# Routing tokens to experts: no groups routed inside the convolution loop, 14 of 16 tiles chosen in its last pass

**Profile.** How to read it: one execution, slowest core, us unless ns; L and a number is a source line. 1 busy time by engine, 2 the same in 40 slices (tenths; PEclk the granted TensorE clock), 3 DMA queues, 4 the chain that set the end, 5 groups by cost and what they waited for, 6 DMA issues and landing times. The chain is left out here.

```text
span 2202.9 us, 28187 instructions
## 1 busy us (share of the span) xinstructions
PE 1967.4 (89%) x10217; PEld 1469.8 (67%) x10218; DVE 1145.3 (52%) x1717; ACT 782.7 (36%) x1340; POOL 439.7 (20%) x378
## 2 busy tenths in 40 slices
PE   2788888889689999999979989897699999999996
PEld 2333333333478888888857877676589898789875
DVE  4777787776332323233246586766444444444442
ACT  2366666667421212121122332222333233333331
POOL 3112222100000000000017756462210202220211
PEclk7799999999799999999989999898799999999998
DMA  6333233330110100000037977673342424442431
GB/s 188 63 68 64 59 64 75 62 62 2 58 58 0 57 0 17 41 0 19 19 98 197 237 201 196 167 203 122 124 111 103 117 72 130 130 128 72 132 92 20
DMA packets 90756, 199.84 MB, mean 91 GB/s; under 512 B 16632, under 2 KB 26968, under 8 KB 90616
## 3 DMA queue, kind: packets, MB, share of 16 engines
q1 hardware_dynamic: 80072, 176.88, 28.9%
q0 software_dynamic: 8960, 18.89, 4.5%
q10 hardware_dynamic: 1584, 2.36, 0.5%
HBM read 151.14 MB, written 23.33 MB: 79 GB/s over the span
## 5 line engine op out<-in xcount | busy, mean ns | idle before, releaser
L360 ACT ACTIVATE a_weights<-a_score_ps 128x512 f32<-128x512 f32 x468 | 254.1, 595 | 162.3 <-PE a_score_ps L615 153.7
L445 DVE TENSOR_REDUCE a_maxima<-a_ring 128x2 f32<-128x1024 f32 x256 | 300.4, 1219 | 20.1 <-PE a_ring L587 20.1
L1665 PE MATMUL c_y<-c_toeplitz,c_kv_hi 128*128 128x512 f32 (+2 forms) x768 | 223.7, 373 | 3.3 <-ACT c_v_t L1446 1.3
L961 DVE TENSOR_TENSOR f_inter<-f_silu,f_gu_ps 128x512 f32<-128x512 f32 x64 | 44.0, 688 | 320.3 <-ACT f_silu L880 320.3
L2049 DVE TENSOR_TENSOR e_inter<-e_silu,e_unit 128x320 f32<-128x320 f32 (+1 forms) x88 | 50.9, 578 | 270.3 <-PE e_unit L2119 209.8
L880 ACT ACTIVATE f_silu<-f_gu_ps 128x512 f32<-128x512 f32 x64 | 38.3, 598 | 378.6 <-PE f_gu_ps L1003 378.6
L2119 PE MATMUL e_unit<-e_x_hi,e_gu_hi 128*128 (+1 forms) x704 | 158.9, 348 | 11.2 <-issue 8.7
L1665 PEld LDWEIGHTS c_y<-c_toeplitz,c_kv_hi 128*128 128x128 f32 x768 | 142.5, 200 | 37.3 <-issue 10.6
L1499 POOL TENSOR_TENSOR c_kv<-c_v_t,r_raw 128x512 f32<-128x512 f32 x128 | 142.5, 1124 | 121.5 <-PE c_y L1669 115.0
L1971 POOL DMA_INDIRECT out<-e_y,r_add_rows x40 | 62.9, 1573 | 514.1 <-DVE e_y L2066 504.9
L2119 PE MATMUL e_unit<-e_x_hi,e_gu_lo 128*128 (+1 forms) x704 | 158.9, 348 | 0.0
(11 more groups left out here) (270 smaller groups left out, 3686.9 us busy)
## 6 DMA issues: line engine op xcount, KB each, us to landing
r_raw<-in_experts SPq DMA_DIRECT2D x64, 768.0 KB, 4.4
r_raw<-in_ctx_heads SPq DMA_DIRECT2D x128, 256.0 KB, 4.9
c_toeplitz<-k_split SPq DMA_DIRECT2D x32, 512.0 KB, 7.2
f_raw<-in_ffn SPq DMA_DIRECT2D x16, 768.0 KB, 6.6
a_ctx_raw<-in_ctx SPq DMA_DIRECT2D x8, 512.0 KB, 3.3
a_stack0q<-a_qk_hi SPq DMA_DIRECT2D x64, 64.0 KB, 2.3
a_stack1k<-a_qk_hi SPq DMA_DIRECT2D x64, 64.0 KB, 2.3
a_stack1q<-a_qk_hi SPq DMA_DIRECT2D x64, 64.0 KB, 2.3
```

The lines of the kernel that those rows point to most:

```text
L360: act.activation(weights[:, step % 2, 2 * u + half, :], score_ps[:, (2 * pair + half) % BANKS, :], ACT.Exp, scale=SCALE).then_inc(exp_done, 1)
L445: dve.tensor_reduce(maxima[:, h // 8, :, h % 8 // 2, tc], unit_banks(("max", m, i)), AX.X, ALU.max).then_inc(taken, 1)
L961: dve.tensor_tensor(inter[:, par, :], silu[:, par, :], gu_ps[:, bank(g, t, m), 1, :], ALU.mult).then_inc(mult_done, 1)
L1665: pe.matmul(y[:, mc * P:T], products[:, h % 2, mc, cols], toeplitz[:, slot, part, 0:T - mc * P], start=(mc == k == 0), stop=False)
```

**Timings so far.**

| | before |
|---|---|
| Median of 3 runs | 2208.36 us (2205.73 to 2209.12) |
| Profiled execution | 2204.63 us, its span 2202.9 us |
| Granted TensorE clock, mean | 0.939 |
| PE busy | 1967.4 us (89%) |
| DVE busy | 1145.3 us (52%) |
| ACT busy | 782.7 us (36%) |
| POOL busy | 439.7 us (20%) |

**Reference program.**

```
x = x + conv(layernorm(x), k, ...)             # outer products, FFT convolution by 32 kernels, sum
xn = layernorm(x)
gate_logits = xn @ gate_kernel                  # 8 experts
w, idx = top_k(gate_logits, 2); w = softmax(w)
combine = sum of w * one_hot(idx)
h0 = xn @ w0[e];  h1 = xn @ w1[e]               # MLP 1024
x = x + combine * ((silu(h0) * h1) @ wo[e])
```

**Modification.** Inside the loop no group is routed. In its last pass, 31, VectorE chooses the experts of tiles 0 to 13 at once and sums the picks ahead of each tile in four additions (`sum_ahead`). Everything else (positions, marks, the whole table, weights, `combine`) is done in `route_last`, first for these 14 tiles, in part while the last tile is normalized and scored, and then for the last two. The table is grown there in 32 matmuls into one PSUM tile. The gathers of the first expert are issued by GpSimd in `route_last` as soon as the row numbers are ready, ahead of `combine`; before, they stood at the start of the experts' block. For this `x_in` is allocated outside both blocks, and three scratch tiles of the loop lie in it.

```diff
-GROUP_TILES = 4
-ROUTE_GROUPS = TILES // GROUP_TILES
+MOST = TILES - 2
+PARTS = (slice(0, MOST), slice(MOST, TILES))
+PAD = 8
...
+    def sum_ahead(self, dve):
+
+        n = MOST + 1
+        source = self.chosen[0]
+        for step, target in ((1, 1), (2, 2), (4, 1), (8, 2)):
+            target = self.chosen[target]
+            op = dve.tensor_tensor(target[:, PAD:PAD + n, :], source[:, PAD:PAD + n, :], source[:, PAD - step:PAD - step + n, :], ALU.add)
...
+    def count_most(self, pe):
+
+        pe.wait_ge(self.chosen_done, 1)
+        place = self.book[:, 0:MOST * EXPERTS]
+        pe.matmul(place, self.ones[:, :], self.chosen[2][:, PAD:PAD + MOST, :].rearrange("p t e -> p (t e)"), start=True, stop=False)
+        pe.matmul(place, self.triangle[:, :], self.sel(0).rearrange("p t e -> p (t e)"), start=False, stop=True).then_inc(self.counted, 1)
...
-                g = group_at(h, CHOOSE)
-                if g is not None:
-                    router.choose(dve, g, 0)
-                g = group_at(h, PLACE)
-                if g is not None:
-                    router.place(dve, g)
+                if h == H - 1:
+                    router.choose(dve, 0, 0)
                 weigh(h, 2)
...
-                g = group_at(h, CHOOSE)
-                if g is not None:
-                    router.choose(dve, g, 1)
-                g = group_at(h, PLACE)
-                if g is not None:
-                    router.weigh(dve, g)
-                    router.carry(dve, g)
-                    router.combine(dve, g)
-                g = group_at(h, GROW)
-                if g is not None:
-                    router.take_table(dve, g)
+                if h == H - 1:
+                    router.choose(dve, 0, 1)
                 if even:
                     weigh_skip(n)
                 weigh(h, 3)
                 if even and n:
                     router.invert(dve, n - 1)
-                g = group_at(h, MARK)
-                if g is not None:
-                    router.mark(dve, g, 0)
-                    router.mark(dve, g, 1)
+                if h == H - 1:
+                    router.sum_ahead(dve)
...
-                g = group_at(h, COUNT)
-                if g is not None:
-                    router.count_tokens(pe, g)
-                g = group_at(h, GROW)
-                if g is not None:
-                    router.grow_table(pe, g, 0)
-                    router.grow_table(pe, g, 1)
                 convolve(h, 2)
...
+        @block.gpsimd
+        def _(pool):
+            for par in range(2):
+                pool.wait_ge(router.xn_stored[par], 16 * TILES // 2)
+            pool.wait_ge(rows_ready, 1)
+            routing.gather(pool, xn_rows, 0)
...
+            router.spread_of(dve, residual, last)
+            router.aggregate(dve, last)
+            router.invert(dve, last)
+            router.place(dve, 0, router.book)
+            router.take_logits(dve, logits_ps, last)
+            router.choose(dve, 1, 0)
+            router.choose(dve, 1, 1)
+            for k in range(2):
+                mark_tiles(0, k)
+                mark_low(0, k)
+            router.weigh(dve, 0)
+            for k in range(2):
+                hold(0, k, 1, router.share[:, k, PARTS[0]])
+            router.place(dve, 1, rest_ps)
+            router.weigh(dve, 1)
+            for k in range(2):
+                mark_tiles(1, k)
+                hold(1, k, 1, router.share[:, k, PARTS[1]])
+                mark_low(1, k)
...
+            dve.tensor_copy(routing.read_rows[:, :], row_f[:, 0, :]).then_inc(rows_ready, 1)
...
+            router.combine(dve)
...
+            router.count_most(pe)
+            router.turn(pe, turn_ps, last)
+            router.score(pe, logits_ps, last)
+            router.count_rest(pe, rest_ps)
+
+            def grow(part, k):
+                for t in range(PARTS[part].start, PARTS[part].stop):
+                    mm = pe.matmul(grown, holds[:, k, t, :, :].rearrange("p n s -> p (n s)"), hot_low[:, k, t, :],
+                                   start=(k == t == 0), stop=(k == 1 and t == TILES - 1))
+                return mm
+
+            pe.wait_ge(marked, 5)
+            grow(0, 0)
+            pe.wait_ge(marked, 6)
+            grow(0, 1)
+            pe.wait_ge(marked, 12)
+            grow(1, 0)
+            grow(1, 1).then_inc(table_full, 1)
```

More of the change, by code:

```diff
@@ L1057, in sem @@
             return ctx.enter_context(nc.semaphore("r_" + name))
-        self.ident = routing.ident
+        self.comb, self.ident = routing.comb, routing.ident
         self.eps, self.gate = sb("eps", [P, 1]), sb("gate", [P, TC, EXPERTS])
@@ L1065, in __init__ @@
         self.pick = [sb(f"pick{k}", [P, TILES, EXPERTS]) for k in range(2)]
-        self.rank, self.rest, self.sel = sb("rank", [P, GROUP_TILES, EXPERTS]), sb("rest", [P, GROUP_TILES, EXPERTS]), sb("sel", [P, TILES, EXPERTS])
-        self.best, self.top, self.diff = sb("best", [P, 2, TILES]), sb("top", [P, GROUP_TILES]), sb("diff", [P, TILES])
-        self.share, self.mix = sb("share", [P, 2, TILES]), sb("mix", [P, 2, GROUP_TILES, EXPERTS])
+        self.rank, self.rest = sb("rank", [P, TILES, EXPERTS]), sb("rest", [P, TILES, EXPERTS])
+        self.chosen = [sb(f"chosen{n}", [P, PAD + 1 + TILES, EXPERTS]) for n in range(3)]
+        self.best, self.top, self.diff = sb("best", [P, 2, TILES]), sb("top", [P, TILES]), sb("diff", [P, TILES])
+        self.share, self.mix = sb("share", [P, 2, TILES]), sb("mix", [P, 2, TILES, EXPERTS])
         self.triangle, self.ones = sb("triangle", [P, P]), sb("ones", [P, P])
-        self.base, self.first_slot = sb("base", [P, ROUTE_GROUPS, EXPERTS]), sb("first_slot", [P, EXPERTS])
+        self.first_slot = sb("first_slot", [P, EXPERTS])
         self.count, self.most = sb("count", [P, EXPERTS]), sb("most", [P, 1])
-        self.pos, self.pos_int = sb("pos", [P, 2, GROUP_TILES]), sb("pos_int", [P, 2, GROUP_TILES], U32)
-        self.part_int = sb("part_int", [P, 2, 2, GROUP_TILES], U32)
-        self.slot_tile, self.slot_low = sb("slot_tile", [P, 2, GROUP_TILES]), sb("slot_low", [P, 2, GROUP_TILES])
+        self.pos, self.pos_int = sb("pos", [P, 2, TILES]), sb("pos_int", [P, 2, TILES], U32)
+        self.part_int = sb("part_int", [P, 2, 2, TILES], U32)
+        self.slot_tile, self.slot_low = sb("slot_tile", [P, 2, TILES]), sb("slot_low", [P, 2, TILES])
         self.iota_int, self.iota = sb("iota_int", [P, P], U32), sb("iota", [P, P])
@@ L1090, in __init__ @@
         self.turned, self.turn_taken, self.logits_full, self.logits_out = sem("turned"), sem("turn_taken"), sem("logits_full"), sem("logits_out")
-        self.routed, self.diff_done, self.exp_done, self.sel_done = sem("routed"), sem("diff_done"), sem("exp_done"), sem("sel_done")
-        self.counted, self.hot_done, self.table_grown, self.table_taken = sem("counted"), sem("hot_done"), sem("table_grown"), sem("table_taken")
+        self.routed, self.diff_done, self.exp_done = sem("routed"), sem("diff_done"), sem("exp_done")
+        self.chosen_done, self.counted = sem("chosen_done"), sem("counted")
         self.steps = 0
-    CONSTS = 2 * EXPERTS + 6
+    CONSTS = 2 * EXPERTS + 9
     def constants(self, pool):
@@ L1101, in constants @@
             pool.memset(self.order[:, e:e + 1], float(EXPERTS - e)).then_inc(self.consts, 1)
-            pool.memset(self.base[:, 0, e:e + 1], float(SLOTS // P * e)).then_inc(self.consts, 1)
+            pool.memset(self.chosen[0][:, PAD, e:e + 1], float(SLOTS // P * e)).then_inc(self.consts, 1)
+        for chosen in self.chosen:
+            pool.memset(chosen[:, 0:PAD, :], 0.0).then_inc(self.consts, 1)
         pool.memset(self.ones[:, :], 1.0).then_inc(self.consts, 1)
-        pool.wait_ge(self.consts, 2 * EXPERTS + 1)
+        pool.wait_ge(self.consts, 2 * EXPERTS + 4)
         pool.affine_select(out=self.triangle[:, :], in_=self.ones[:, :], compare_op=ALU.is_gt, fill=0.0, base=0,
@@ L1188, in take_logits, with choose @@
         dve.tensor_copy(self.logits[:, n, :], bank[:, 0:EXPERTS]).then_inc(self.logits_out, 1)
[L1190 to L1201, removed]
+    def choose(self, dve, part, k):
+        tiles = PARTS[part]
+        shape = [P, tiles.stop - tiles.start, EXPERTS]
@@ L1202, in choose @@
         if k == 0:
             dve.wait_ge(self.logits_out, tiles.stop)
+        left = (self.logits, self.rest)[k][:, tiles, :]
+        rank, top, best, picked = self.rank[:, tiles, :], self.top[:, tiles], self.best[:, k, tiles], self.pick[k][:, tiles, :]
         self.after(dve, dve.tensor_reduce(best, left, AX.X, ALU.max))
-        self.after(dve, dve.tensor_tensor(self.rank[:, :, :], left, self.over_experts(best), ALU.is_equal))
-        self.after(dve, dve.tensor_tensor(self.rank[:, :, :], self.rank[:, :, :], order, ALU.mult))
@@ L1209, in choose @@
+        self.after(dve, dve.tensor_tensor(picked, rank, top.unsqueeze(2).broadcast_to(shape), ALU.is_equal))
         if k == 0:
```

(200 more changed lines are left out.)

28 lines of the change are left out of this document (10 added, 18 removed).

**After the run.** Change in run time: -2.5%.

The changed kernel took 2152.60 us as the median of 4 runs (2149.25 to 2155.37), the kernel before 2208.16 us with its 4 runs (2205.73 to 2209.12). The ratio is 0.975, with a 95% interval of 0.973 to 0.977: 55.6 us less. The forecast was 2160 us, from 2146 to 2180.

The account below looks back on a forecast made before the run. TensorE was taken to pace the convolution loop if VectorE frees the banks in time. Removing 60 us of routing, less 4 us of picks and 8 us of later gathers, gave 48 us less: 2160 us, range 2146 to 2180.

Parts of the forecast that it names:

- the core of the forecast: Convolution loop: three groups routed inside it cost 60 us, some 20 each, which the change removes.
- 56 us were forecast: Convolution loop: 60 us removed with the routed groups, less 4 us added for picks and additions in the last pass.
- An undisturbed pass: Convolution loop without routing: about 57 matmul records at 63 in 10 us, about 9.1 us a pass, 282 us for 31.
- 9 us of its 69: Loop, first to last sum: 351 us less 282 us leaves 69 us, of which only 60 were counted as lost to groups.
- The mechanism: Loop: TensorE sets the pace if VectorE frees banks in time; tiny routing instructions are slow beside GpSimd, two taking 2.24 us.
- the opposite case: Loop stalls set by DMA transfers and GpSimd stay; only 12 us of new serial work show, 2220 us; chance of slower 0.04.
- The picks and sums in the last pass: Last loop pass: eleven picks of 112 elements and four additions, about 0.3 us each, 4 us added.
- The row numbers: Routing stage: expected ready 10 to 11 us later, as the table is no longer three quarters made beforehand.
- Marking: Routing stage: marking 14 tiles takes VectorE about 3.5 times a 0.68 us row and its like, 6 us more.
- Growing the table: Routing stage: 28 matmuls more at 0.41 us each, 11.5 us, half of it behind the marks.
- The step that failed: Routing stage to first expert: issuing the gathers inside the stage gives about 2.5 us back.
- 8 us were forecast: First expert's first gather: starts 8 us later counted from the loop's end, after the 2.5 us given back.

**Why the prediction was right in its core, and which step failed.**

- That the groups inside the loop cost it some 60 us was the core of the forecast, and it holds: from its first to its last sum the loop took 351 us and now takes 293.9 us, 290.5 us without the 3.4 us in which TensorE still stands still, so the groups had cost 60.7 us. Net of the picks that the last pass got, 56 us were forecast and 57.6 us came. This is the main cause of the measured 55.6 us: with no group routed in the loop, TensorE's waits fell from 27.5 to 3.4 us, some 17 to 18 us that a lowered clock had cost vanished, and 15 us of its matmuls left the loop.
- The way to the 60 us had a wrong term. An undisturbed pass was put at 9.1 us, 57 records at 63 in 10 us, so that 31 passes would take 282 us. Before any routing the sums of the products begin at 1234.76, 1253.78 and 1272.80 us, 19.0 us for two passes: 9.5 us each, 59 records at 62 in 10 us, at a clock of 1.00. The forecast left 9 us of its 69 with the loop and did not say what they were; they are this longer pass, and no stops.
- The mechanism was right as well: small VectorE instructions, stretched beside GpSimd, delay the products that free the banks. `tensor_scalar` instructions of 8 elements took 1.21 and 0.99 us in the loop, where they take 0.17 with GpSimd at rest, and ended with GpSimd's instruction. Ahead of the longest stop, of 4.55 us, nine routing instructions kept VectorE 6.7 us between two products. In VectorE's time the stretching is the larger part (75.4 us of routing in the loop, an estimated 27.8 us at the lengths of the routing stage); what TensorE's waits would have been without it is not shown.
- That neither GpSimd nor the DMA engines would take over the pace was right, and the opposite case, in which these set the stops and the stops stay, did not come about: with 63 records in 10 us where there had been 33, GpSimd was 6.5 us busy, and the DMA share 0.84. But at this pace the DMA engines are busy without a break in other stretches (a share of 1.01 to 1.06), and VectorE waited for input transfers for 23.9 us in the loop after, at most 4.9 us at a time, where it had been 2.2 us. Of TensorE's 3.4 us of stops, 2.3 come behind such waits.
- The picks and sums in the last pass were put at 4 us. They took VectorE 4.6 us, but cost the loop about 1: TensorE waited 1.1 us ahead of the last sum.
- The row numbers were expected 10 to 11 us later after the loop's end; they came 6.0 us later. Marking, VectorE's wide comparisons that say which slot each row fills, was put at 6 us more, and from the first mark to the first matmul of the table it takes 8.2 us instead of 1.6, 6.6 more. Growing the table was put at 11.5 us more, half of it behind the marks, so 5.75 net. It came out at 5.6 net, but in another way: the 32 matmuls took 8.94 us, 0.28 us each and not 0.41, since the clock rose under them from 0.54 (1492 to 1496 us) to 1.00, and none of them began before the 14 tiles were marked. What was put at nothing is what left the chain. From the last tile's scores to the first mark it now takes 2.8 us instead of 7.7, because counting and positions of 14 tiles were done (1478.6 us) before those scores came (1481.1 us) and the last two tiles' ran beside the marks. And the row numbers come 1.1 us behind the table's last matmul instead of 2.6, with `combine` now behind them. With these 4.9 and 1.5 us taken from 6.6 and 5.6, 5.9 of the 6.0 us are accounted for.
- The step that failed is that gathers issued within the routing stage give 2.5 us back. From the row numbers to the first expert's matmul it now takes 23.1 us where it had taken 17.5 us, so there 5.6 us are lost. The first gather does start 1.1 us behind the row numbers where it had been 3.0 us, and so 4.1 us later after the loop's end, where 8 us were forecast. But VectorE ended its part of the stage at 1505.0 us, GpSimd issued its last gather at 1508.7 to 1509.6 us, and ScalarE's first instruction of the experts' block came only at 1514.5 us, 4.8 us behind that. Before, the block began 1.1 us after the last VectorE instruction, and splits of weights and transposes ran while the gathers landed; now they run after them, one behind the other. As the two traces read, the block's end waits for GpSimd, so the gathers moved ahead hold up all other engines: ScalarE and GpSimd itself begin the next block at the same moment (1514.47 and 1514.49 us). What GpSimd does in the 4.8 us no row names; a gather takes 4.5 us to land in the median, which fits a wait for the last one. That it is this wait is argued, not shown: the kernel with the gathers put back was not run.
- No change was forecast for the experts, and their instructions are the same; yet this part took 7.8 us less in the profiled execution. It is spread over several experts: the time between their first additions was 85.1, 89.1, 69.9, 70.2, 89.2, 70.1 and 68.4 us before, and 84.7, 88.1, 69.2, 67.8, 84.7, 74.7 and 66.3 us after, one of them longer. Of the 7.8 us, TensorE stood still 4.4 us less, the end of the span included (26.5 us for 30.9), and was 3.3 us less busy (597.4 us for 600.8), at a mean clock of 0.99 for 0.98. The runs of the changed kernel lie 6.1 us apart by themselves. Whether it is this spread or an effect stays open.

In sum, in the profiled executions, the loop gave 57.6 us and not 56, the stages behind it cost 11.6 us and not 8, and the experts gave 7.8 us that were not counted on: 53.8 us less where 48 were forecast. The experts' 7.8 us outweigh the 3.6 us by which the stages cost more, so a part of the closeness of 2160 to 2152.6 us is luck: the lost 5.6 us ahead of the first expert were covered by a gain that no term of the forecast held.

**What to carry to other kernels.**

Count what a small instruction on a helper engine costs where it stands, not what it costs alone: 120 small VectorE instructions between the products that free PSUM banks cost TensorE 21.5 us of waits for these products, and then a part of its clock in the stretch behind each longer wait. Three groups that cost a tight loop some 60 us cost 6.0 us in a stage of their own, where GpSimd is at rest and one wide instruction replaces several narrow ones. And if work is moved ahead across the end of a block, look at what the end of that block then waits for: here the next block began 4.8 us behind the last gather's issue, and an early issue that holds up the end of a block is a late start for everybody else.

**What was not expected of the hardware.**

- A VectorE instruction delayed by GpSimd waited for the end of GpSimd's whole instruction (0.17 us became 1.21 and 0.99 us, with ends 0.02 and 0.03 us apart), while reductions of one SBUF tensor beside it kept their 0.19 us.
- A block whose last work is indirect DMAs on GpSimd ended 4.8 us after the last of them was issued, where a block that ended with VectorE's instructions let the next begin after 1.1 us.
- Matmuls of the same form took 0.41 us each in a burst of 8 and 0.28 us each in a burst of 32, both begun after some idle time: the granted clock was 0.58 in the short burst, and in the long one 0.54 up to 1496 us and 1.00 from there.
